# A macaron layer on one core: stages and shared units placed anew, four sequences normalised at the start

## The chip, the cores and the metric

The kernel runs on one core of a Trainium2 chip. TensorE (PE) multiplies, VectorE (DVE), ScalarE (ACT) and GpSimd (POOL) do the rest, SyncE (SP) issues most transfers; each engine has one queue of instructions, worked in order, and they meet by semaphores. The metric is the device time of one execution in microseconds, the median of several.

## The reference

Four sequences of 512 tokens, 128 wide, go through half a feed-forward layer, sliding-window attention and half a feed-forward layer, each on the layer norm of what came before:

```python
x = x + 0.5 * ffn(_layernorm(x))      # a
x = x + attn(_layernorm(x))           # per sequence; 8 heads of 16, window 32, a sink
x = x + 0.5 * ffn(_layernorm(x))      # b, same weights as a
# ffn: softmax over 8 experts, the 2 best kept and scaled to sum 1
#   out  = sum over the 2 experts of  w_e * (gelu(x @ W1[e] + b1[e]) @ W2[e] + b2[e])
#   out += gelu(x @ sW1 + sb1) @ sW2 + sb2          # the shared expert; F = 512
```

## The kernel before, in words

The tokens are two halves, A (sequences 0 and 1) and B (2 and 3). Phase 0 is the first feed-forward layer for A, phase 1 for B, phase 2 the second layer for A, phase 3 for B. Of every phase there are eight *shared units* (S0 to S3: two sequences g by four blocks c of 128 hidden columns, 512 tokens each) and 23 *routed units* or tiles (R0 to R3: 128 places for tokens of one expert each). A unit has a first product into the PSUM tile z, a gelu on ACT, and two steps later (`LAG`) a second product into y. `ORDER` (L41) gives their sequence: S0, R0, R1, S1, R2, S2, R3, S3.

Every engine runs a loop over steps n, one unit per step: PE the first product of unit n and the second of unit n - 2; ACT the gelu of n and `rows_out` (L824), which copies a tile's result to `ysb`; POOL `give_back` (L445, an indirect DMA that scatters a tile's result to DRAM, at step n + 3) and `gather` (L433, an indirect DMA that fetches the 128 rows of a tile, seven tiles ahead); SP `copy_weights` (L366), which copies the chosen expert's first weights to `w1_tile`, three tiles ahead and a ring of four. All other stages stand in hand-written tables (`PE_AT`, `ACT_AT`, `DVE_AT`, `POOL_AT`, `SP_AT`): a stage's number is the step at whose end its engine issues it, in order of the numbers. A stage whose input is late holds all that is behind it on its engine. `B0` = 36 and `B1` = 63 are the steps at which attention of A and of B begins.

Routing of a phase is a chain over all engines: `statistics` and `shift` (DVE), `inv_std` (POOL: rstd), `normalized` and `pre_hi` (ACT), `pre_lo` (DVE); `store_rows` (SP, L358) puts the normalised rows into DRAM as two float16 halves; `turn_tokens` and `logits` (PE), `pick_experts` (DVE), `positions` (PE), `place_pairs` (DVE, L1071), which ends with each tile's expert `te`; `tell_slots` (PE), `know_rows` (DVE, L1109). Then gathers may start, no earlier than step `KNOWN`, and `turn_rows` (PE) and `evict_rows` (ACT) turn two gathered tiles into `xgt`. When the last eight give-backs of a phase have landed, `load_y` (SP, L379) fetches the results by token, and `combine` (DVE, L1125) adds them to x by their gates; only then is the half ready for attention or for the store.

Attention of a sequence is again a chain: statistics, transposes (`att_tr`, L678), queries, keys and values, `split`, scores, `smax` (L1196), `exp`, transposed probabilities (`pt`), `pv`, `pv_norm`, `proj`, `xadd` (L1237). It runs between tiles, A's inside R1 and B's inside R2.

At the start ACT and DVE normalise sequences 0 and 1; sequences 2 and 3 follow at steps 10 to 13, inside R0. The routed weights W1 are split into two float16 parts: the high part by ACT (`split_hi`), the low part by DVE (`split_lo`, L1148) at steps 2 and 4.

Of the kernel before, what the change touches and what calls it, by code (L numbers as in the profile page):

```python
# [29 lines left out]
def units_of(part, ph):  # L30
    if part == "S":
        return [Unit(ph, False, g, c) for g in range(2) for c in range(4)]
    return [Unit(ph, True, i, 0) for i in range(RT)]
# [5 lines left out]
R0 = [UNITS.index(Unit(ph, True, 0, 0)) for ph in range(4)]  # L39
S0 = [UNITS.index(Unit(ph, False, 0, 0)) for ph in range(4)]  # L40

LAG = 2

# [5 lines left out]
def routed_no(ph, i):  # L49
    return ROUTED.index(R0[ph] + i)  # L50


def attention_at(table, base, first):

    return {(name, first + b) + tuple(rest): base + at for name, steps in table.items()
            for (b, *rest), at in steps.items()}
# [3 lines left out]
PE_ATT = dict(att_tr={(0,): 2.1, (1,): 3.1}, qk={(0,): 3.5, (1,): 5.5}, v={(0,): 3.6, (1,): 5.6},  # L60
              scores={(0, 0): 6.1, (0, 1): 6.2, (1, 0): 9.1, (1, 1): 9.2},
              pt={(0, 0): 10.5, (0, 1): 10.7, (1, 0): 13.5, (1, 1): 13.7},
              pv={(0, 0): 11.5, (0, 1): 11.7, (1, 0): 14.5, (1, 1): 14.7}, proj={(0,): 12.8, (1,): 16.1})
ACT_ATT = dict(att_xn={(0,): 0.6, (1,): 1.6}, att_hi={(0,): 2.1, (1,): 3.1}, qk32={(0,): 3.5, (1,): 5.5},
               exp={(0,): 9, (1,): 12},
               pt32={(0, 0): 10.5, (0, 1): 10.7, (1, 0): 13.5, (1, 1): 13.7})
DVE_ATT = dict(att_stats={(0,): 0.1, (1,): 0.3}, att_lo={(0,): 2.1, (1,): 3.1},
               split={(0,): 3.5, (1,): 7.5}, vals={(0,): 3.7, (1,): 5.7},
               smax={(0, 0): 6.1, (0, 1): 6.2, (1, 0): 9.1, (1, 1): 9.2},
               pv_norm={(0, 0): 11.5, (0, 1): 11.7, (1, 0): 14.5, (1, 1): 14.7}, xadd={(0,): 12.8, (1,): 16.1})  # L70
POOL_ATT = dict(att_pow={(0,): 0.2, (1,): 0.4}, xres={(0,): 2, (1,): 3})

B0, B1 = R0[0] + RT + 5, S0[1] + 9


def half_at(att, phase, rest):

    out = dict(rest)
    for h, base in enumerate((B0, B1)):
        out.update(attention_at(att, base, 2 * h))  # L80
        for (name, *arg), at in phase.items():
            if name in ("stats", "lo", "xn", "pow"):
                out[(name, 4 + 2 * h + arg[0])] = base + at
            else:
                out[(name, 2 + h, *arg)] = base + at
    return out
# [17 lines left out]
ACT_AT = half_at(ACT_ATT, {("xn", 0): 13.9, ("xn", 1): 16.9, ("tanh",): 20.05}, {
    ("xn", 2): 10.6, ("xn", 3): 11.6, ("tanh", 0): 2.7, ("tanh", 1): 16, ("w_hi",): 19.2})
POOL_AT = half_at(POOL_ATT, {("pow", 0): 12.9, ("pow", 1): 16.2}, {("pow", 2): 10.1, ("pow", 3): 10.2})
SP_AT = half_at({}, {("rows",): 17.6}, {
    ("rows", 0): -1, ("rows", 1): 14, ("attention",): 0, ("load_y", 0): B0 - 2, ("load_y", 1): R0[1] + RT + 3,
    ("load_y", 2): R0[2] + RT + 3, ("store", 0): S0[2] + 8, ("store", 1): S0[2] + 11})
SPLIT_HI_AT = {e: e // 2 for e in range(8)}  # L110
SPLIT_LO_AT = {e: 2 + 2 * (e // 4) for e in range(8)}

ROWS_AHEAD, WEIGHTS_AHEAD = 7, 3
KNOWN = [4, 22, B0 + 22, B1 + 22]
# [25 lines left out]
def macaron_kernel(nc, x_in, sink_in, wq_in, bq_in, wk_in, bk_in, wv_in, bv_in, wo_in, bo_in,  # L140
# [22 lines left out]
    with ExitStack() as ctx:  # L163
# [170 lines left out]
        def _(sp):  # L334
# [79 lines left out]
            for e in range(E):  # L414
                load_w(e)
# [974 lines left out]
```

## Time and profile before

| | |
|---|---|
| three runs | 413.89, 415.49, 416.33 us; median 415.49 |
| the profiled execution | 414.37 us, span of its instructions 412.6 us |
| mean granted TensorE clock | 0.897 of full speed |
| busy | PE 313.8 us, weight loads 275.4, ACT 238.2, POOL 203.7, DVE 172.8 |
| chain that ended last | PE 39%, DVE 26%, issue 10%, POOL 10%, ACT 7%, DMA 7% |

The profile counts an engine as busy while an instruction runs. Matmuls are pipelined, so that a busy PE need not be at its peak. No engine is busy for the whole span, and the chain that ended last changes engine all the time: the question is in each stretch which engine the others wait for.

### The profile page before, as it was taken

Reading aid. Unit: us, or ns where it says so; the run is one execution under the profiler, and the core shown is the slowest. Engines: PE = TensorE matmul, PEld = TensorE weight load, DVE = VectorE, ACT = ScalarE, POOL = GpSimd, SP = SyncE. Lnnn points to the kernel's source line nnn. Section 1 sums busy time; section 2 is a strip of 40 time slices with the busy share of each in tenths; the row PEclk is TensorE's granted clock in tenths of the full one; section 3 lists DMA queues with packets and bytes.
Section 4 is the critical chain, followed back from the end, with each engine's and each line's share of the span. In section 5 each row is a group of like instructions: output and inputs, shape, how many; then the busy total and the mean of one; then the engine's idle time right before and its main releaser. Section 6 shows DMA issues by size and latency. Waiting matters only on the chain.

```text
span 412.6 us, 10771 instructions
## 1 busy us (share of the span) xinstructions
PE 313.8 (76%) x3599; PEld 275.4 (67%) x3599; DVE 172.8 (42%) x624; ACT 238.2 (58%) x666; POOL 203.7 (49%) x221
## 2 busy tenths in 40 slices
PE   0744949599747778899549669879967699987992
PEld 0433949599647557889437657668867479976981
DVE  5893435600016367535472545864436522000004
ACT  5631587466744858596413388586955147856740
POOL 5006167777763876030405267550724175777610
PEclk9985969889996899998787959999997699989998
DMA  8924316446443244211133223241322066645241
GB/s 252 332 60 135 104 52 226 130 126 207 160 147 137 90 130 125 66 54 52 52 108 135 73 72 123 88 121 55 84 88 95 8 200 210 219 154 157 97 123 51
DMA packets 39172, 50.51 MB, mean 122 GB/s; under 512 B 5760, under 2 KB 23246, under 8 KB 39120
## 3 DMA queue, kind: packets, MB, share of 16 engines
q1 hardware_dynamic: 33152, 37.72, 26.7%
q0 software_dynamic: 5888, 12.07, 11.2%
q8 instruction: 32, 0.52, 0.5%
q14 instruction: 20, 0.16, 0.1%
q10 hardware_dynamic: 80, 0.03, 0.0%
HBM read 16.32 MB, written 9.18 MB: 62 GB/s over the span
## 4 chain that ended last, share of the span: by engine, by line
PE 39%; DVE 26%; issue 10%; POOL 10%; ACT 7%; DMA 7%; SPq 0%; DVEq 0%; ACTq 0%; POOLq 0%
PE y L562 9%; PE y L577 5%; POOL yd L450 4%; POOL xg L442 4%; PE m L741 4%; PE z L526 3%; DVE x L1135 3%; PE z L528 3%; PE z L527 3%; DVE mx L1196 2%; DVE stage L1171 2%; DMA xg<-xr,from_row 2%; DVE stats L1003 2%; POOL rstd L431 2%; DVE at_lane L1096 2%
## 5 line engine op out<-in xcount | busy, mean ns | idle before, releaser
L816 ACT ACTIVATE h<-z,w_tile 128x128 f32<-128x128 f32 x368 | 104.9, 370 | 37.7 <-PE z L528 35.4
L450 POOL DMA_INDIRECT yd<-ysb,to_row x92 | 92.0, 1000 | 63.4 <-ACT ysb L829 45.2
L442 POOL DMA_INDIRECT xg<-xr,from_row x92 | 90.3, 982 | 61.3 <-issue 35.0
L562 PE MATMUL y<-w,h 128*128 x736 | 110.4, 297 | 0.0
L562 PEld LDWEIGHTS y<-w,h 128*128 128x128 f32 x736 | 98.4, 207 | 1.3 <-issue 0.6
L526 PE MATMUL z<-xgt,w_tile 128*128 128x128 f16 x368 | 70.7, 227 | 22.6 <-issue 8.1
L528 PE MATMUL z<-xgt,w_tile 128*128 128x128 f16 x368 | 71.1, 228 | 0.0
L527 PE MATMUL z<-xgt,w_tile 128*128 128x128 f16 x368 | 71.0, 228 | 0.0
L526 PEld LDWEIGHTS z<-xgt,w_tile 128*128 128x128 f16 x368 | 37.6, 102 | 28.6 <-issue 27.2
L870 ACT ACTIVATE xgt<-m 128x512 f16<-128x512 f16 (+1 forms) x48 | 27.8, 578 | 31.9 <-PE m L623 27.1
L821 ACT ACTIVATE h<-z,sb 128x512 f32<-128x512 f32 x32 | 21.9, 688 | 39.7 <-PE z L599 39.6
L431 POOL TENSOR_TENSOR rstd<-ve,half 128x4 f32<-128x4 f32 x12 | 12.4, 1031 | 65.6 <-DVE ve L1010 65.6
L1041 DVE SCALAR_TENSOR_TENSOR x<-y,x 128x512 f32<-128x512 f32 x8 | 5.5, 691 | 93.2 <-PE y L582 93.2
L849 ACT ACTIVATE xn<-x,nmr,rstd 128x128 f32<-128x128 f32 x48 | 19.8, 495 | 33.0 <-DVE nmr L1015 18.7
L577 PEld LDWEIGHTS y<-w,h 128*128 128x128 f32 x256 | 35.7, 205 | 4.6 <-issue 1.4
L528 PEld LDWEIGHTS z<-xgt,w_tile 128*128 128x128 f16 x368 | 37.8, 103 | 0.0
L527 PEld LDWEIGHTS z<-xgt,w_tile 128*128 128x128 f16 x368 | 37.5, 102 | 0.1
L577 PE MATMUL y<-w,h 128*128 128x128 f32 x256 | 36.1, 288 | 0.0
L1135 DVE SCALAR_TENSOR_TENSOR x<-stage,s_gate,x 128x128 f32<-128x128 f32 x64 | 18.1, 347 | 36.1 <-DMA stage<-yd 35.7
L623 PE MATMUL m<-ident,xg 128*128 128x128 f16 x184 | 20.1, 224 | 13.9 <-DMA xg<-xr,from_row 11.6
L829 ACT ACTIVATE ysb<-y 128x128 f32<-128x128 f32 x92 | 26.2, 285 | 6.9 <-PE y L565 6.9
L623 PEld LDWEIGHTS m<-ident,xg 128*128 128x128 f16 x184 | 13.1, 100 | 17.0 <-issue 7.3
(199 smaller groups left out, 492.5 us busy)
## 6 DMA issues: line engine op xcount, KB each, us to landing
w_tile<-w SPq DMA_DIRECT2D x92, 258.0 KB
stage<-yd SPq DMA_DIRECT2D x8, 512.0 KB, 3.9
stage<-in_L_ffn_W_dram SPq DMA_DIRECT2D x8, 256.0 KB, 6.3
w<-in_L_ffn_W_dram SPq DMA_DIRECT2D x8, 256.0 KB, 6.1
xr<-xs SPq DMA_DIRECT2D x8, 256.0 KB, 3.3
xg<-xr,from_row POOLq DMA_INDIRECT x92, 2.6
yd<-ysb,to_row POOLq DMA_INDIRECT x92, 2.7
x<-in_L_attn_x_dram SPq DMA_DIRECT2D x4, 256.0 KB, 4.5
```

The source lines that it names most:

```text
L442: pool.indirect_dma_start(out=xg[:, r % XR, :], out_offset=None, in_=xr[ph], in_offset=bass.IndirectOffsetOnAxis(ap=from_row[:, ph, i:i + ...
L450: pool.indirect_dma_start(out=yd[ph], out_offset=bass.IndirectOffsetOnAxis(ap=to_row[:, ph, i:i + 1], axis=0), in_=ysb[:, r % YR, :], in_o ...
L526: pe.matmul(part, w[:, c, :], hi, start=(c == 0), stop=False, skip_group_check=True)
L527: pe.matmul(part, w[:, c, :], lo, start=False, stop=False, skip_group_check=True)
L528: op = pe.matmul(part, w[:, FC + c, :], hi, start=False, stop=True, skip_group_check=True)
L562: pe.matmul(to, h32[:, u % HB, c * P:(c + 1) * P], w2[:, bass.ds(e, 1), c, :].rearrange("p a d -> p (a d)"), start=(c == 0), stop=False, s ...
L577: op = pe.matmul(to[:, t * D:(t + 1) * D], h32[:, u % HB, t * P:(t + 1) * P], w2[:, SHARED, c, :], start=(c == 0 and t == 0), stop=False, ...
L623: op = pe.transpose(bank16(k)[:, at:at + P], xg[:, r % XR, part * D:(part + 1) * D], ident16[:, :])
L816: op = act.activation(h32[:, u % HB, cols], z[:, u % 2, cols], ACT.Gelu, bias=bias[:, c:c + 1], scale=1 / WS)
L829: act.activation(ysb[:, r % YR, :], y[:, Y_USE[u] % 2, 0:D], ACT.Copy).then_inc(y_used[Y_USE[u] % 2], 1)
L870: act.activation(xgt[:, q % XT, 0:n].rearrange("p t k d -> p (t k d)"), bank16(k)[:, 0:2 * n * P], ACT.Copy)\
L1135: op = dve.scalar_tensor_tensor(to, yc[:, t, k, :], s_gate[:, ph, k, t:t + 1], to, ALU.mult, ALU.add)
```

## The change

The units come in another order. S1's first half (sequence 2) stands ahead of R0, its second half inside R0 after twelve tiles; S2 stands between R1 and R2; S3's first half stands between R2 and R3 and its second half behind R3. Eight steps without a unit close the loop.

All four sequences are normalised ahead of the first unit; the rings for that have four places. Every stage has a new number in the tables (DVE's in hundredths; PE's and ACT's are now issued in two groups, one between a step's two products and one after). Attention of A begins eight tiles into R1; B's statistics, transposes, queries, keys and values stand ahead of R2's first tile, the rest in its first twelve. `pick_experts` and `place_pairs` are cut into two stages each (`gap`, `tiles`), `queries_keys32` too (`qkhi`). `statistics` and `shift` are separate stages.

The low parts of W1 move from DVE to POOL; ACT makes a scaled copy for each in place. The second-layer bias is split in nine rows, goes through DRAM, and enters the products as two rows rather than 128. W1 is loaded ahead of W2. `w1_tile` has six places, weights are copied four tiles ahead and rows gathered eight ahead; "ahead" now counts tiles and not steps.

The core of the diff:

```diff
-ORDER = [("S", 0), ("R", 0), ("R", 1), ("S", 1), ("R", 2), ("S", 2), ("R", 3), ("S", 3)]
-UNITS = [u for part in ORDER for u in units_of(*part)]
+ORDER = [("S", 0, 0, 1), ("S", 1, 0), ("R", 0, 0, 12), ("S", 1, 1), ("R", 0, 12, RT), ("R", 1, 0, RT), 
+         ("S", 2, 0, 1), ("R", 2, 0, RT), ("S", 3, 0), ("R", 3, 0, RT), ("S", 3, 1), ("none", 8)]
...
-ROWS_AHEAD, WEIGHTS_AHEAD = 7, 3
-KNOWN = [4, 22, B0 + 22, B1 + 22]
+ROWS_AHEAD, WEIGHTS_AHEAD = 8, 4
+KNOWN = [11, 31, 69, 94]
+def ahead(r, by):
+    return max(STEP[ROUTED[max(r - by, 0)]], KNOWN[UNITS[ROUTED[r]].ph])
...
+PE_AT = {
+    ('tr', 1, 0): 1.01, ('tr', 1, 1): 1.015, ('pos', 0): 3.51, ('idx', 0): 10.01, ('tr', 1, 2): 11.51,
...
+    ('xtr', 1, 3): 44.01, ('xtr', 1, 4): 45.51, ('xtr', 1, 5): 47.01, ('att_tr', 0): 49.01, ('qk', 0): 50.01,
...
+    ('tr', 2, 3): 65.515, ('logits', 2): 65.53, ('pos', 2): 67.51,
+    ('att_tr', 2): 69.51, ('att_tr', 3): 69.52, ('idx', 2): 69.53, ('qk', 2): 69.54, ('v', 2): 69.55, ('v', 3): 69.56,
+    ('qk', 3): 69.57, ('xtr', 2, 0): 69.58, ('scores', 2, 0): 71.51, ('scores', 2, 1): 71.52, ('xtr', 2, 1): 71.53,
...
+DVE_AT = {
+    ('lo', 2): 0, ('evict', 1, 0): 2.86, ('evict', 1, 1): 2.865, ('gap', 0): 3.33, ('lo', 3): 4, ('place', 0): 4.45,
+    ('tiles', 0): 9.39, ('gates', 0): 10.02, ('final', 0): 10.76, ('wo',): 11.02, ('masks',): 11.09,
...
+    ('gates', 1): 14.63, ('place', 1): 19.13, ('tiles', 1): 22.75, ('final', 1): 31.59, ('comb', 0, 0): 44.42,
+    ('comb', 0, 1): 45.37, ('att_stats', 0): 46.6, ('att_stats', 1): 47.37, ('att_shift', 0): 48.12,
...
+    ('lo', 5): 65.45, ('evict', 2, 2): 65.71, ('evict', 2, 3): 65.715, ('pick', 2): 66.16, ('comb', 1, 0): 67.61,
+    ('comb', 1, 1): 69.01, ('att_stats', 2): 69.11, ('att_stats', 3): 69.18, ('att_shift', 2): 69.25,
+    ('gap', 2): 69.26, ('att_shift', 3): 69.31, ('place', 2): 69.32, ('att_lo', 2): 69.63, ('att_lo', 3): 69.66,
+    ('tiles', 2): 69.69, ('final', 2): 69.74, ('gates', 2): 69.8, ('vals', 2): 69.81, ('vals', 3): 69.86,
...
+POOL_AT = {
+    ('att_pow', 0): 47.57, ('att_pow', 1): 49.3, ('xres', 0): 52.77, ('xres', 1): 56.3, ('pow', 4): 60.77,
+    ('pow', 5): 64.19, ('xres', 2): 69.01, ('xres', 3): 69.12, ('att_pow', 2): 69.18, ('att_pow', 3): 69.25,
+    ('pow', 6): 79.95, ('pow', 7): 81.94,}
+SP_AT = {
+    ('attention',): 0, ('rows', 1): 4, ('load_y', 0): 42, ('rows', 2): 65, ('load_y', 1): 65, ('rows', 3): 84,
+    ('load_y', 2): 96, ('store', 0): 108, ('store', 1): 109, ('load_y', 3): 123, ('store', 2): 131,
+    ('store', 3): 131.5,}
...
+            def store_biases():
+                sp.wait_ge(b_hi_done, 1)
+                sp.dma_start(bd[0], b_hi[:, :]).then_inc(b_stored, 16)
+                sp.wait_ge(b_split, 1)
+                sp.dma_start(bd[1], b_lo[:, :]).then_inc(b_stored, 16)
...
             load_x(3)
+            load_w2(SHARED)
+            store_biases()
             for e in range(E):
-                load_w(e)
-            for n in range(-1, NU + LAG):
+                load_w1(e)
+            load_biases()
+            store_rows(0)
+            for e in range(E):
+                load_w2(e)
...
+            def split_lo(e):                                   # on POOL
+                pool.wait_ge(w_scaled, e + 1)
+                pool.tensor_tensor(w1_part(e, 1), w1_raw[:, e].rearrange("p (c f) -> p c f", f=P), w1_part(e, 0),
+                                   ALU.subtract).then_inc(w1_split, 1)
...
+            for n in range(NSTEP):                             # PE; ACT likewise
+                if n in UNIT_AT:
+                    first_product(UNIT_AT[n])
+                extras(n, 0)
+                if n - LAG in UNIT_AT:
+                    second_product(UNIT_AT[n - LAG])
+                extras(n, 1)
...
+                act.activation(w1_part(e, 0), w1_raw[:, e].rearrange("p (c f) -> p c f", f=P), ACT.Copy, scale=WS)
+                act.activation(w1_raw[:, e], w1_raw[:, e], ACT.Copy, scale=WS).then_inc(w_scaled, 1)
...
             for g in range(2):                                 # ACT, ahead of its loop
                 normalized("pre", g)
                 pre_hi(g)
-            split_hi(SHARED, 0)
+            split_shared_hi()
+            for g in range(2, 4):
+                normalized("pre", g)
+                pre_hi(g)
...
+            for b in range(2):                                 # DVE, ahead of its loop
+                statistics("pre", b)
+            shift("pre", 0)
+            statistics("pre", 2)
+            shift("pre", 1)
...
+            split_biases_lo()
+            pre_lo(0)
+            statistics("pre", 3)
+            shift("pre", 2)
+            pre_lo(1)
             for q in range(4):
                 evict_tokens(0, q)
-            split_lo(SHARED, 0)
+            split_shared_lo()
             pick_experts(0)
-            split_biases_lo()
+            shift("pre", 3)
```

In steps of the new order R0 begins at 12, R1 at 39, S2 at 62, R2 at 70, S3 at 93, R3 at 97, and S3's second half at 120.

## Rows read from the trace of the kernel before

**Rows 1.** Groups by line and form: busy us, mean ns | idle before, its releasers.

```profile
L450 POOL DMA_INDIRECT yd<-ysb,to_row x92 | 92.0, 1000 | 63.4 <-ACT ysb L829 45.2 <-issue 18.1
L442 POOL DMA_INDIRECT xg<-xr,from_row x92 | 90.3, 982 | 61.3 <-issue 35.0 <-DVEq L1118 23.2 <-PE m L623 2.4
L456 POOL TENSOR_TENSOR xres<-x,bo 128x512 f32<-128x512 f32 x4 | 5.1, 1280 | 0.1
```

**Rows 2.** Stretches of 5 us: busy PE, PEld, DVE, ACT, POOL; clock, DMA share, GB/s.

```profile
30.00:35.00 5.00, 0.00 (x0) 0.00 (x0) 4.37 (x12) 0.00 (x0) 2.48 (x2) 0.50 0.05 13
...
95.00:100.00 5.00, 4.93 (x62) 4.70 (x60) 0.00 (x0) 4.39 (x17) 3.78 (x5) 1.00 0.58 205
...
120.00:125.00 5.00, 0.00 (x0) 0.00 (x0) 2.45 (x9) 0.00 (x0) 1.95 (x2) 0.82 0.91 326
...
150.00:155.00 5.00, 3.55 (x114) 2.39 (x112) 3.38 (x7) 1.18 (x4) 3.78 (x5) 1.00 0.34 105
```

**Rows 3.** Timeline of POOL: start and length in us, instruction, idle time before and releaser.

```profile
32.10 1.54 POOL L442 DMA_INDIRECT xg<-xr,from_row  x1 [23.22 <-DVEq L1118]
...
55.61 1.52 POOL L442 DMA_INDIRECT xg<-xr,from_row  x1 [0.18 <-issue]
...
115.14 0.98 POOL L450 DMA_INDIRECT yd<-ysb,to_row  x1 [0.30 <-issue]
...
303.85 1.04 POOL L431 TENSOR_TENSOR rstd<-ve,half 128x4 f32<-128x4 f32 x1 [5.32 <-DVE ve L1010]
...
329.99 1.00 POOL L442 DMA_INDIRECT xg<-xr,from_row  x1 [0.30 <-issue]
...
393.91 0.97 POOL L450 DMA_INDIRECT yd<-ysb,to_row  x1 [0.62 <-ACT ysb L829]
```

**Rows 4.** Timeline of PE, tiles' first products (L526) and an attention transpose (L678).

```profile
125.28 0.27 PE L526 MATMUL z<-xgt,w_tile 128*128 128x128 f16 x1 [6.02 <-DMA w_tile<-w]
...
128.43 0.31 PE L526 MATMUL z<-xgt,w_tile 128*128 128x128 f16 x1
...
130.87 0.61 PE L678 MATMUL m<-ident,xn 128*128 128x128 f32 x4
...
226.85 0.22 PE L526 MATMUL z<-xgt,w_tile 128*128 128x128 f16 x1
...
228.47 0.22 PE L526 MATMUL z<-xgt,w_tile 128*128 128x128 f16 x1
```

**Rows 5.** Timeline of DVE.

```profile
17.29 0.20 DVE L1060 TENSOR_SCALAR sel<-rank 128x64 f16<-128x64 f32 x1
...
194.55 0.69 DVE L1237 TENSOR_TENSOR x<-m,xres 128x512 f32<-128x512 f32 x1 [2.03 <-PE m L752]
...
209.44 0.23 DVE L1076 TENSOR_TENSOR kk<-m,c 128x64 f32<-128x64 f32 x1 [1.98 <-PE m L647]
...
217.52 0.18 DVE L1107 TENSOR_SCALAR te<-count 128x23 int32<-128x23 f32 x1
...
259.49 1.29 DVE L1196 TENSOR_REDUCE mx<-m 128x8 f32<-128x512 f32 x2 [2.55 <-PE m L599]
...
301.55 0.69 DVE L1237 TENSOR_TENSOR x<-m,xres 128x512 f32<-128x512 f32 x1 [2.47 <-PE m L752]
...
405.36 4.53 DVE L1135 SCALAR_TENSOR_TENSOR x<-stage,s_gate,x 128x128 f32<-128x128 f32 x16
```

**Rows 6.** Timeline of ACT at the start.

```profile
9.15 1.63 ACT L849 ACTIVATE xn<-x,nmr,rstd 128x128 f32<-128x128 f32 x4
...
16.16 0.69 ACT L821 ACTIVATE h<-z,sb 128x512 f32<-128x512 f32 x1 [3.14 <-PE z L599]
16.74 1.14 ACT L834 ACTIVATE w<-stage 128x512 f16<-128x512 f32 x2
```

**Rows 7.** Timeline of SP's queue.

```profile
118.71 0.96 SPq L388 DMA_DIRECT2D stage<-yd  x2
```

**Rows 8.** DMA issues by line: count, KB each, median us to landing.

```profile
stage<-yd SPq DMA_DIRECT2D x8, 512.0 KB, 3.9
```

More of the change, by code:

```diff
@@ L27, with units_of, routed_at, shared_at @@
 RT = 23
-def units_of(part, ph):
+def units_of(part, ph, *which):
     if part == "S":
-        return [Unit(ph, False, g, c) for g in range(2) for c in range(4)]
-    return [Unit(ph, True, i, 0) for i in range(RT)]
-ORDER = [("S", 0), ("R", 0), ("R", 1), ("S", 1), ("R", 2), ("S", 2), ("R", 3), ("S", 3)]
-UNITS = [u for part in ORDER for u in units_of(*part)]
-NU = len(UNITS)
-R0 = [UNITS.index(Unit(ph, True, 0, 0)) for ph in range(4)]
-S0 = [UNITS.index(Unit(ph, False, 0, 0)) for ph in range(4)]
-LAG = 2
+        return [Unit(ph, False, g, c) for g in which for c in range(4)]
+    return [Unit(ph, True, i, 0) for i in range(*which)]
+LAG = 2
+ORDER = [("S", 0, 0, 1), ("S", 1, 0), ("R", 0, 0, 12), ("S", 1, 1), ("R", 0, 12, RT), ("R", 1, 0, RT),
+         ("S", 2, 0, 1), ("R", 2, 0, RT), ("S", 3, 0), ("R", 3, 0, RT), ("S", 3, 1), ("none", 8)]
+UNITS, STEP = [], []
+NSTEP = 0
+for part, *which in ORDER:
+    added = [] if part == "none" else units_of(part, *which)
+    UNITS += added
+    STEP += range(NSTEP, NSTEP + len(added))
+    NSTEP += which[0] if part == "none" else len(added)
+NU = len(UNITS)
+UNIT_AT = {n: u for u, n in enumerate(STEP)}
+def routed_at(ph, i):
+    return UNITS.index(Unit(ph, True, i, 0))
+def shared_at(ph, g):
+    return UNITS.index(Unit(ph, False, g, 0))
 ROUTED = [u for u, unit in enumerate(UNITS) if unit.routed]
@@ L49, in routed_no @@
 def routed_no(ph, i):
[L50 to L63, printed above, removed]
@@ L71 @@
[L71 to L86, printed above, removed]
@@ L104 @@
[L104 to L109, printed above, removed]
+    return ROUTED.index(routed_at(ph, i))
@@ L694, in values @@
                 bank_free(pe, k)
+                moved(pe, USE[("att_tr", b)])
+                if b == 0:
+                    pe.wait_ge(aw_ready, 1)
                 for j in range(HS):
@@ L963, in _ @@
                 pre_hi(g)
-            split_hi(SHARED, 0)
-            act.wait_ge(b_loaded, 4 * 16)
-            act.wait_ge(dve_made, 2)
-            act.activation(wb2[0:64, :, :], b_raw[:, :, :], ACT.Copy).then_inc(b_hi_done, 1)
-            for n in range(NU + LAG):
-                if n < NU:
-                    gelu(n)
-                if n >= LAG and UNITS[n - LAG].routed:
-                    rows_out(n - LAG)
+            split_shared_hi()
+            for g in range(2, 4):
+                normalized("pre", g)
+                pre_hi(g)
+            for n in range(NSTEP):
+                if n in UNIT_AT:
+                    gelu(UNIT_AT[n])
+                extras(n, 0)
+                if n - LAG in UNIT_AT and UNITS[UNIT_AT[n - LAG]].routed:
+                    rows_out(UNIT_AT[n - LAG])
                 for e, at in SPLIT_HI_AT.items():
                     if at == n:
-                        split_hi(e, e + 1)
-                extras(n)
+                        split_hi(e)
+                extras(n, 1)
         @block.vector
@@ L1295, in extras @@
                         pick_experts(*arg)
+                    if name == "gap":
+                        chosen_gap(*arg)
                     if name == "place":
                         place_pairs(*arg)
+                    if name == "tiles":
+                        tile_experts(*arg)
                     if name == "final":
@@ L1336, in _ @@
             dve.tensor_copy(identb[:, :], ident[:, :]).then_inc(dve_made, 1)
-            for g in range(2):
-                statistics("pre", g)
-            for g in range(2):
-                shift("pre", g)
-            numbers()
+            for b in range(2):
[3 more added lines that the diff above has]
+            shift("pre", 1)
             dve.wait_ge(gate_hi_done, 1)
```

262 lines of the change are left out of this document (146 added, 116 removed).

## The prediction

> **What bounds the kernel now.** I read the totals by line first. POOL issues 92 gathers and 92 give-backs at 0.98 and 1.00 us [rows 1]; with the 0.30 us gap that stands before nearly every one (115.14 and 393.91 are such rows, [rows 3]) a routed tile costs POOL 2.57 us, against 1.62 on PE at full clock (226.85 to 228.47, [rows 4]). So I took the stretches next. At 95 to 100 us POOL is busy 3.78 of 5 us, which is all that the gaps leave, while DVE does nothing [rows 2]: a block of routed tiles runs at POOL's pace wherever POOL has tiles in hand. But 184 such instructions are only 236 us. The rest is time in which POOL has nothing to issue, and its own rows say where [rows 3]: until 32.10 for the first index (the gap there is 23.22 us); between the ninth gather and 55.61, where two rstd instructions for half B stand ahead of the gathers; around 120 to 125, where PE and ACT do nothing [rows 2]; then the slow stretch of attention. PE's rows mark the same places: a tile at 125.28 waited 6.02 us for its weight copy, sequence 0's first attention transpose is at 130.87, R2's first product at 226.85 [rows 4]. DVE's rows give the chains: sequence 1's residual at 194.55, sequence 2's first maximum at 259.49, sequence 3's residual at 301.55 [rows 5].
>
> So the kernel is seven stretches end to end. I price each in the new order, counting from the span's start.
>
> **The change, part by part.** *Opening to the first gather (before 32.10).* ACT now does four normalisations (1.63 us and a copy of some 0.6, [rows 6]) ahead of the first gelu, and the last needs a DVE shift that stands behind the first selection. Selection ended at 17.49 [rows 5]; DVE has one more statistics ahead of it, so 18.5. The first gelu comes at 18.5 + 2.2 = 20.7, not 16.16 [rows 6]; behind it on ACT wait all gelus, and for them PE from its third unit on. Steps 0 to 3 then hold one gelu (0.69) and four copies of 0.57 where two stood (1.14 for two, [rows 6]): 3.0 us a step, against 1.6 for PE. Gelu 4 starts at 32.7. PE takes five more steps of 1.6 until unit 7 is done, 40.7; the expert list, moved behind the addition of that unit, takes 1.1 and the rows 0.6: first gather at 42.5. It is 10.4 late, and against that four more shared units (6.2 us of PE) and half B's tokens are out of the way. The eight low halves moved from DVE to POOL cost 1.28 each by the nearest POOL row of that size [rows 1]: 10.2, in POOL's idle 23 us [rows 3], ending near 34. Were they 2.3 each they would reach the gather. Bounds of this stretch: 36 (the shift is not late) to 50 (PE at half clock).
>
> At nothing I put: the bias in two rows instead of 128 (as many columns in the product), its way through DRAM and the weight loads behind it on SP (ten microseconds before ACT wants them), half A's row store behind those loads (its gathers start 20 us later), two residuals and two rstd on POOL ahead of R2's gathers (4.7 us in its wait for the index), the rings of 6 and 8 and the copies four tiles ahead. Without that cover a late weight load would delay ACT one for one; I allow 0 to +2 together, and down to -2 for fewer waits of SP.
>
> *To sequence 0's transpose (before 130.87).* What the old order lost to the two rstd instructions is gone, but POOL started later. Ahead of R0's last give-back stand 33 gathers and 23 give-backs: 42.5 + 0.6 + 55 x 1.285 = 113.8, against 115.14 [rows 3]. The load of y waits for it as before (issued 3.57 later, 118.71, [rows 7]; landed 3.9 after, [rows 8]). Both combines (4.53 for two, [rows 5]) now precede the statistics, and POOL reaches its rstd only behind 67 of its instructions, at 129.2. With 1.05, a shift of 0.2 and 1.63 on ACT the transpose is at 132. So the removed stall is given back: what is late next is POOL's queue, and PE still stalls, at step 46, since the load of y stands ahead of the weight copy on SP. Its tile waits till about 125, like the one at 125.28. Bounds 125 to 139.
>
> *Attention of 0 and 1 (130.87 to 194.55: 63.7).* The stages keep their sequence, and each sequence its chain of waits between PE, ACT and DVE, with as many steps around it (46 to 62, before 36 to 52). Half-step places save a tile's wait here and there; against that, waits of ACT (transposed rows, the exponent) now stand ahead of rows_out. I take 63, the row of before: 195. Bounds 50 (the shorter chain below) to 76 (three more tiles at the price under *Slower*).
>
> *To R2's first product (before 32.3 after the residual).* S2 covers it instead of S1. On DVE two combines (4.53) and two statistics (1.6 each: 303.85 less the residual's end at 302.24) now stand between selection and placing. DVE waited 1.98 for the positions [rows 5], and that goes. 32.3 + 7.7 - 2 = 38: 233. Placing itself is 209.44 to 217.70. Bounds 33 to 46. It is 6 us later than 226.85, but with all of S0 to S2 behind it and with attention 2 and 3 already normalised and projected.
>
> *R2 to sequence 3's residual.* Here lies the gain. Before, 32.6 us pass from R2's first product to sequence 2's first maximum (226.85 to 259.49), since combines, statistics and projections come inside R2. Now they lie in the routing wait. From that maximum to the residual's end it is 42.8 (259.49 to 302.24), and the order there is much the same: with some 2.5 for the scores, 45, against 75.4. 278. Bounds 38 to 56.
>
> *To R3's first gather.* 27.8 before (302.24 to 329.99). The chain is the same, its units now R2's last tiles and half of S3: 27, so 305. Bounds 24 to 33.
>
> *R3 to the end (before 82.6).* POOL needs 46 x 1.285 = 59, and the last give-back of R2 stands behind eight new gathers; the load of y waits for that, and the copies of R3's fifth tile wait behind the load. That idles POOL some 4 us, as it idled before. The last give-back is issued at T + 64; 3.5 to the load, 3.9 to land, 4.53 for the combines, 2.7 to store (the combines end at 409.89 and the span at 412.6): 79. 305 + 79 = 384. Four of S3's units fewer stand at the end. Bounds 75 to 85.
>
> The profiled execution is 414.37 for a span of 412.6, so 1.77 lies around it: 385.8. The median shown is 1.1 above it: **387**.
>
> **Where the skill weighs in.** The clock was 0.50 at 30 to 35, where PE stood, and 1.00 at 150 to 155, where PE was busy 3.55 of 5 [rows 2]; a tile at the lower level took 3.15 (125.28 to 128.43) against 1.62 [rows 4]. I took the opening at full clock. The Trainium skill (TensorE: Matmul & The Clock Gate, Part 1) says that the throttled clock is the default state and that activity releases it. That speaks against an opening in which PE works half of each step: by the rule it and the steps behind it would run at 1.2 GHz, by the row at 2.4.
>
> **Rivals.**
> *Chain shorter (20%).* DVE is busy 3.38 of 5 us at 150 to 155 [rows 2]; that share of 63.7 is 43 us of work for a pair of sequences, with some 5 to get in, 48. If half-step places let it run without waits, the two attention stretches lose 15 and 8: 364. For it: that share. Against: the old order kept its waits at the same stages.
> *Half clock (10%).* PE at 1.2 GHz in the opening: six steps of 1.5 more, 9, and about as much again when it comes late out of R1's and R2's waits, less what POOL hides: 401. For it: the low level after every stall, 0.50 at 30 to 35; against it: 1.00 at 150 to 155 with PE busy 3.55 of 5 [rows 2].
> *The new waits eat the gain (4%).* The wait in S2 and the fifth tile of R3 each cost 12 more, since a load of y behind POOL's backlog holds SP and with it every weight copy: 411 to 415.
> *Slower (6%).* In-order queues jam in attention: a stage that now sits in the first half of a step holds ACT, so the gelu behind it, so PE's next tile, so POOL. Place: steps 49 to 62 and 70 to 81. Price: a tile that meets such a wait takes 5 to 6 us where 1.62 would do, 4 more; the sum leaves 28 us of gain, so from seven further such tiles it is lost, and with ten it is 427. For it: the wait of 6.02 at 125.28, and POOL's 5.32 before the rstd at 303.85 [rows 3, 4]. Against: only two or three stages changed their order.
>
> **How the numbers follow.** My forecast has 60%, its own range 374 to 400. The ends 364 and 406 leave about 9% out on either side: they take in the faster rival, the clock rival, and the stretch bounds, which rarely fall together. Half a percent, 2 us, is what a measurement can tell here. Faster: 0.60 + 0.20 + 0.10 + 0.01 = 0.91; within it 0.03, the rest of the third rival; slower 0.06.
>
> **What would show it.** First gather near 42 and no POOL gap at rstd; a PE stall ended by a weight copy near 118 to 125; first transpose near 132; a PE gap of over 10 us ended by placing just ahead of R2; under 50 us from R2's first product to the last residual. If that last is above 70, the main step is wrong; if the transpose comes near 120, POOL's queue was not the limit.

## The result, and the profile after

The changed kernel takes 404.07 us (median of 4 runs, 402.87 to 406.75) where the kernel before took 415.91 beside it (4 runs, 413.89 to 419.62): a ratio of 0.971, 95% interval 0.963 to 0.980. Some runs of a kernel take over 1.5% longer than its fastest; ratios leave these out, while the times given are medians of all. The change is faster, as forecast, but by 2.9% and not by the 6.9% of the 387 us. The profiled execution has a span of 405.0 us (412.6 before) at a mean granted clock of 0.915 (0.897).

Read by the prediction's own seven stretches (lengths in us; for the kernel before and after, and for the unedited kernel in a second profile, taken beside the later experiments):

| stretch | before | forecast | after | after, second profile |
|---|---|---|---|---|
| start to R0's first gather | 32.1 | 42.5 | 41.6 | 41.8 |
| to sequence 0's transposition | 98.8 | 89.5 | 94.4 | 93.2 |
| to sequence 1's residual | 63.7 | 63 | 60.4 | 60.4 |
| to R2's first product | 32.3 | 38 | 42.1 | 42.0 |
| to the end of sequence 3's residual | 75.4 | 45 | 47.5 | 47.5 |
| to R3's first gather | 27.8 | 27 | **38.2** | **38.7** |
| to the end of the span | 82.6 | 79 | 80.8 | 82.1 |

The forecast of the spans is 384, the measured one 405: 21 us, of which 11.2 lie in one stretch that the change was expected to leave as it was, the way to R3's first gather. These are the rows behind the middle columns, from the timeline of the changed kernel (start and length in us, engine, line, instruction; in brackets the idle time before it and what ended that); they answer to [rows 3 to 5].

```profile
41.60 1.17 POOL L498 DMA_INDIRECT xg<-xr,from_row  x1 [9.21 <-DVEq L1204]
...
127.09 0.27 PE L590 MATMUL z<-xgt,w_tile 128*128 128x128 f16 x1 [4.46 <-DMA w_tile<-w]
...
136.01 0.63 PE L742 MATMUL m<-ident,xn 128*128 128x128 f32 x4 [0.21 <-ACT xn L922]
...
196.40 0.69 DVE L1322 TENSOR_TENSOR x<-m,xres 128x512 f32<-128x512 f32 x1 [1.53 <-PE m L819]
...
238.48 0.22 PE L590 MATMUL z<-xgt,w_tile 128*128 128x128 f16 x1 [0.74 <-ACT xgt L942]
...
285.31 0.69 DVE L1322 TENSOR_TENSOR x<-m,xres 128x512 f32<-128x512 f32 x1 [2.82 <-PE m L819]
...
324.21 0.98 POOL L498 DMA_INDIRECT xg<-xr,from_row  x1 [0.38 <-issue]
```

The large step held: from R2's first product to the end of sequence 3's residual it is 47.5 us where it was 75.4. Sequence 2's first maximum shows that it is the step meant: it now comes 5.1 us behind R2's first product, not 32.6, and the 42.4 us from there to the end are the 42.8 of before.

```profile
243.60 1.29 DVE L1281 TENSOR_REDUCE mx<-m 128x8 f32<-128x512 f32 x2 [0.67 <-PE m L663]
```

Then the same timeline shows where 11 us went, between the residual at 285.31 and R3's gather at 324.21:

```profile
286.18 0.84 PE L687 MATMUL m<-ident,xg 128*128 128x128 f16 x12
...
287.61 1.41 POOL L487 TENSOR_TENSOR rstd<-ve,half 128x4 f32<-128x4 f32 x1 [0.30 <-DVE ve L1090]
...
289.48 0.27 PE L687 MATMUL m<-ident,xg 128*128 128x128 f16 x2 [2.45 <-DMA xg<-xr,from_row]
...
294.10 0.40 PE L687 MATMUL m<-ident,xg 128*128 128x128 f16 x2 [4.35 <-DMA xg<-xr,from_row]
...
294.89 0.26 PE L590 MATMUL z<-xgt,w_tile 128*128 128x128 f16 x1 [0.39 <-issue]
...
296.37 1.14 ACT L884 ACTIVATE h<-z,w_tile 128x128 f32<-128x128 f32 x4 [7.66 <-PE z L592]
298.63 1.64 ACT L922 ACTIVATE xn<-x,nmr,rstd 128x128 f32<-128x128 f32 x4
...
300.96 0.69 DVE L1104 TENSOR_TENSOR xs<-xn,xs 128x512 f16<-128x512 f32 x1 [11.75 <-ACT xs L933]
```

The last rstd is done at 289.0, so ACT could normalise sequence 3 then. It does so at 298.63. On ACT's queue the gelu of step 82 stands ahead of it; that waits for TensorE's first product of step 82 (294.89); and ahead of that, in TensorE's queue, stand four row transpositions (`xtr` of pairs 6 to 9, all behind step 81). Three pairs are turned without a wait, twelve products at 286.18. The fourth, pair 9, waits for the gathers of its two tiles in turn (2.45 and 4.35 us). The thirteenth tile of R2 needs pair 6 alone: it waits for rows that the nineteenth and twentieth will need.

### The profile page after: what moved, and what is told of

Read it like the earlier page. It is cut to its first block, busy times and chain, and to the rows that moved or that the text cites. A ratio compares the mean times of both kernels' runs of the same rounds, so it can differ in the third digit from the quotient of the medians.

```text
span 405.0 us, 10771 instructions
## 1 busy us (share of the span) xinstructions
PE 325.6 (80%) x3591; PEld 277.1 (68%) x3599; DVE 167.2 (41%) x615; ACT 245.9 (61%) x674; POOL 212.1 (52%) x228
## 4 chain that ended last, share of the span: by engine, by line
PE 46%; POOL 15%; DVE 11%; issue 11%; DMA 10%; ACT 6%; SPq 1%; DVEq 0%; POOLq 0%; ACTq 0%
PE y L626 15%; POOL xg L498 8%; POOL yd L506 6%; DMA xg<-xr,from_row 6%; PE z L590 5%; PE m L808 4%; PE z L592 3%; PE z L591 3%; PE y L629 2%; DVE x L1221 2%; PE y L641 2%; PE m L796 2%; PE m L687 1%; PE m L819 1%; DMA x<-in_L_attn_x_dram 1%
## 5 line engine op out<-in xcount | busy, mean ns | idle before, releaser
L626 PE MATMUL y<-w,h 128*128 x736 | 107.4, 292 | 0.0
L626 PEld LDWEIGHTS y<-w,h 128*128 128x128 f32 x736 | 96.0, 202 | 1.9 <-issue 0.3
L641 PEld LDWEIGHTS y<-w,h 128*128 128x128 f32 x256 | 35.6, 207 | 3.5 <-issue 0.6
L942 ACT ACTIVATE xgt<-m 128x512 f16<-128x512 f16 (+1 forms) x48 | 26.9, 584 | 16.6 <-PE m L687 15.4
L687 PE MATMUL m<-ident,xg 128*128 128x128 f16 x184 | 18.4, 226 | 15.7 <-DMA xg<-xr,from_row 14.4
L687 PEld LDWEIGHTS m<-ident,xg 128*128 128x128 f16 x184 | 11.5, 100 | 20.1 <-DMA xg<-xr,from_row 12.1
L629 PE MATMUL y<-wb,ones 2*128 x92 | 20.9, 227 | 0.0
```

The lines of the kernel that those rows point to most:

```text
L626: pe.matmul(to, h32[:, u % HB, c * P:(c + 1) * P], w2[:, bass.ds(e, 1), c, :].rearrange("p a d -> p (a d)"), start=(c == 0), stop=False, s ...
L629: pe.matmul(to, ones16[0:2, :], wb2[:, bass.ds(e, 1), :].rearrange("p a d -> p (a d)"), start=False, stop=True, skip_group_check=True).the ...
L641: op = pe.matmul(to[:, t * D:(t + 1) * D], h32[:, u % HB, t * P:(t + 1) * P], w2[:, SHARED, c, :], start=(c == 0 and t == 0), stop=False, ...
L687: op = pe.transpose(bank16(k)[:, at:at + P], xg[:, r % XR, part * D:(part + 1) * D], ident16[:, :])
L942: act.activation(xgt[:, (ph * PAIRS + q) % XT, 0:n].rearrange("p t k d -> p (t k d)"), bank16(k)[:, 0:2 * n * P], ACT.Copy)\
```

## The experiments

Ratios are to the kernel before, run beside each. Twelve profiles of kernels that leave attention of A untouched show its stretch (sequence 0's transposition to sequence 1's residual) at either 60.4 to 61.5 us (six) or 56.4 to 57.9 (six), with one order of instructions. They fall apart by TensorE's granted clock. Cut into pieces of 5 us from the transposition on, each of the six long ones has a piece at 0.50 to 0.73 in its first 45 us, and none of the short ones has a piece below 1.00 there. These are two windows of the unedited kernel (60.4 us), then the same of the first kernel of experiment 8 (56.4 us; busy us of PE, PEld, DVE, ACT, POOL; clock, DMA share, GB/s):

```profile
140.00:145.00 5.00, 4.87 (x25) 3.46 (x26) 0.69 (x1) 4.95 (x13) 2.03 (x2) 0.66 0.21 73
175.00:180.00 5.00, 5.00 (x44) 4.81 (x44) 2.13 (x8) 4.89 (x10) 0.30 (x1) 0.69 0.02 5
```

```profile
140.00:145.00 5.00, 4.63 (x123) 3.92 (x121) 1.88 (x4) 5.00 (x15) 2.03 (x2) 1.00 0.24 82
175.00:180.00 5.00, 5.00 (x53) 4.69 (x50) 2.23 (x11) 4.04 (x15) 2.00 (x2) 1.00 0.05 15
```

That the low clock makes those stretches long is likely, since TensorE is busy 4.87 and 5.00 of these 5 us, but nothing here tests it, and why it fell in one execution and not in another is not shown. So I compare stretches and timed ratios, not the ends of single profiles.

**The unedited kernel again.** 

> The changed kernel once more, unedited, as a yardstick on the same chip for the three others. Every theory: span 402 to 406, ratio to before 0.965 to 0.975; the block of phase 0's routed tiles, 2 to 3 us longer in the first profile than in those of two edits that leave it alone, comes out as in those: sequence 0's transposition at 133 to 134 instead of 136.0.

Measured: 405.89 us, ratio 0.970 (0.963 to 0.977), span 405.7. The transposition comes at 134.98, later than the 133 to 134 expected. From the first gather it takes 93.2 us, against 94.4 in the first profile and 91.7 to 93.4 in six profiles of kernels that are edited only behind it: that stretch varies by up to 2.7 us with one program.

**1. Two of the four pairs later.**

```diff
 PE_AT
-    ('xtr', 2, 8): 81.53, ('xtr', 2, 9): 81.54,
+    ('xtr', 2, 8): 83.51, ('xtr', 2, 9): 85.01,
 ACT_AT
-    ('xevict', 2, 8): 81.53,
+    ('xevict', 2, 8): 83.51,
```

> Two of the four row transpositions that stand bunched on TensorE ahead of the thirteenth routed tile of phase 2 (pairs 8 and 9) move behind tiles 13 and 15, with pair 8's eviction on ScalarE. Theory 'bunch': the 11 us by which the last-but-two stretch came out too long are TensorE's wait for gathers that those two pairs need (4.35 us at 294.10, 2.45 us at 289.48), through gelu(82) to the normalisation of sequence 3 (ready 289.05, ran 298.63). Then that normalisation runs at 289 to 291, phase 3's first gather falls from 324.2 to 315 to 317, and the span from 405 to 396 to 398 (ratio to before about 0.955). Rival 'pace': the gathers and scatters on GpSimd (2.6 us a pair) hold the tiles anyhow and the wait comes back at tiles 14 to 18, or the routing chain on VectorE stands on the tiles behind: normalisation earlier, but first gather at 321 to 324 and span 402 to 405 (0.97).

Measured: 402.9 us, ratio 0.968 (0.961 to 0.975), span 401.8. Timeline of this kernel:

```profile
283.85 0.69 DVE L1322 TENSOR_TENSOR x<-m,xres 128x512 f32<-128x512 f32 x1 [2.82 <-PE m L819]
...
288.54 1.63 ACT L922 ACTIVATE xn<-x,nmr,rstd 128x128 f32<-128x128 f32 x4
...
301.37 0.37 PE L687 MATMUL m<-ident,xg 128*128 128x128 f16 x2 [2.75 <-DMA xg<-xr,from_row]
...
304.23 0.23 DVE L1130 TENSOR_SCALAR lg<-m 128x64 f32<-128x64 f32 x1 [6.28 <-PE m L663]
...
320.27 0.98 POOL L498 DMA_INDIRECT xg<-xr,from_row  x1 [0.38 <-issue]
```

The normalisation runs 4.7 us behind the residual's start instead of 13.3: the cause named above is right for that wait. (Of the two pairs only pair 9 had waited: the 2.45 and 4.35 us are both its own.) But the stretch only falls from 38.2 us to 35.7. The next rows show why: the logits stand on TensorE behind pairs 10 and 11, whose last gather lands at 301.37, and DVE waits 6.28 us for them. The figures are nearly the rival's, the cause is not: it is a second bunch.

**2. The second half of that chain alone, and both halves.** The second edit puts everything of phase 3's routing ahead of what it stood behind:

```diff
 PE_AT
-    ('tr', 3, 2): 86.51, ('tr', 3, 3): 86.515, ('xtr', 2, 10): 86.53, ('xtr', 2, 11): 86.54,
-    ('logits', 3): 87.01, ('pos', 3): 89.01, ('idx', 3): 93.51,
+    ('tr', 3, 2): 84.52, ('tr', 3, 3): 84.525, ('logits', 3): 85.515, ('pos', 3): 87.51,
+    ('xtr', 2, 10): 88.51, ('xtr', 2, 11): 89.51, ('idx', 3): 91.51,
...
-KNOWN = [11, 31, 69, 94]
+KNOWN = [11, 31, 69, 92]
```

(with the two evictions beside their pairs, `tanh` of phase 3 at 90.01, `pick` and `gap` of phase 3 at 87.1 and 87.5, and in the run alone pair 9's eviction at 83.51.) Alone:

> The second half of the routing edit alone: the logits, the counting product, the product of the places and phase 3's gathers ahead, row pairs 10 and 11 later; pairs 8 and 9 stay bunched ahead of the thirteenth tile. Theory 'two waits in series': the normalisation of sequence 3 still runs 13 us behind the residual (298), only the wait behind it goes: selection at 303 to 305 (311.5 unedited, 295.4 with both halves), phase 3's first gather at 314 to 317, span 397 to 400 (ratio 0.958 to 0.963). Rival 'second wait alone': the first bunch hides behind the chain; selection at 295 to 298, gather at 306 to 309, span 390 to 393 (0.95). Rival 'first wait alone': no change, gather at 321 to 324, span 403 to 406.

With the edit of experiment 1:

> With the spread rows of the first experiment, and now the whole routing chain of phase 3 placed ahead of what it waited for: on TensorE the second pair of token transpositions behind tile 14, the logits behind tile 15, the counting product behind tile 17, the product of the places behind tile 21; row pairs 10 and 11 two tiles ahead of their use instead of six; on GpSimd the gathers of phase 3 two steps earlier. Theory 'bunch': what was won at the normalisation was lost again at pairs 10 and 11 (2.75 us for a gather at 301.37, the logits at 304 behind them). Then the selection ends at 297 to 300 (306.7 in the first experiment, 312.1 in the changed kernel), phase 3's first gather comes at 309 to 312 (320.3, 324.2), 27 us behind sequence 3's residual as in the kernel before, and the span ends at 392 to 396 (ratio 0.945 to 0.95). Rival 'pace': GpSimd's gathers and scatters, 2.57 us a tile, keep phase 2's last tiles where they are; gather not before 316, span 398 or more (0.96).

Measured alone: 401.51 us, ratio 0.967 (0.962 to 0.972), the stretch 34.1 us. Both: 396.42 us, ratio 0.951 (0.946 to 0.957), the stretch 26.1. Timeline of the kernel with both:

```profile
280.29 0.69 DVE L1322 TENSOR_TENSOR x<-m,xres 128x512 f32<-128x512 f32 x1 [2.82 <-PE m L819]
...
284.99 1.64 ACT L922 ACTIVATE xn<-x,nmr,rstd 128x128 f32<-128x128 f32 x4
...
292.94 0.22 DVE L1130 TENSOR_SCALAR lg<-m 128x64 f32<-128x64 f32 x1 [2.55 <-PE m L663]
...
307.12 0.98 POOL L498 DMA_INDIRECT xg<-xr,from_row  x1 [0.52 <-issue]
...
328.84 0.27 PE L590 MATMUL z<-xgt,w_tile 128*128 128x128 f16 x1 [4.71 <-DMA w_tile<-w]
```

Against the 38.7 us of the unedited kernel one half gives 3.0, the other 4.6, both 12.6. Neither is enough alone. With the first half the normalisation runs 8.6 us sooner, but 5.6 of them are lost again behind it, at pairs 10 and 11 and on the way to the counting. With the second half the logits come 3.8 us sooner behind the normalised rows, but those are as late as before, 13.0 us behind the residual. In the two unedited profiles pairs 10 and 11 had waited for gathers 0.27 us or not at all: what the second half takes away there is no wait for rows, but the late place of the stages themselves. The timed ratios tell neither half alone from no edit (0.968 and 0.967 against 0.970); they do tell both.

26.1 is the 27 of the forecast: the price was right for a chain that nothing stands ahead of. GpSimd's pace, the rival, is refuted for this stretch. The last stretch is 83.8 us, not 82.1, so 1.7 of the 12.6 are lost again there. R3's fifth tile still waits 4.71 us for its weights (328.84).

**3. The load of y later.** `load_y` of phase 2 from step 96 to 106, its combination from 104.3 to 114.3, the two stores to 118 and 119.

> On SyncE the load of phase 2's results goes from ahead of the copy of phase 3's fifth weight tile to ten steps later, with the combination behind it and the two stores of the first sequences. Theory 'held copy' (as the prediction had it): the 7.3 us ahead of phase 3's fifth tile shrink to 2 to 3, GpSimd's idle time there (some 4 us) goes, and the stretch from phase 3's first gather to the end falls from 80.8 to 76 or 77: span 400 to 402. Rival 'paid elsewhere': the same wait returns where the load now stands or GpSimd's pace has absorbed it; the stretch stays at 80 to 82, span 403 to 406; if the late combination and stores run into the last ones, 83 and more.

Measured: 400.29 us, ratio 0.961 (0.955 to 0.966); the last stretch 78.3 us against 82.1. R3's fifth tile, from the unedited kernel; then the fourth and fifth from this one:

```profile
343.34 0.27 PE L590 MATMUL z<-xgt,w_tile 128*128 128x128 f16 x1 [5.36 <-DMA w_tile<-w]
```

```profile
335.15 0.31 PE L590 MATMUL z<-xgt,w_tile 128*128 128x128 f16 x1
...
337.20 0.23 PE L590 MATMUL z<-xgt,w_tile 128*128 128x128 f16 x1
```

In the unedited kernel the tile waits 5.36 us for weights whose copy stands on SyncE behind the load; with the load later it waits for nothing: 2.05 us from the fourth tile (335.15) to the fifth instead of 7.30. "Held copy" is right, in size too: the stretch gives 3.8 us where 3.8 to 4.8 were expected.

**4. The shared units back behind R1.** `ORDER` has `("R", 0, 0, RT), ("R", 1, 0, RT), ("S", 1, 1)` again; every stage keeps its place beside the same unit.

> The four shared units of phase 1's second sequence leave phase 0's routed tiles (12 of 23 done) and stand behind phase 1's routed tiles again, ahead of phase 2's shared units; all later stages keep their places beside the same units. Theory 'own time': in phase 0 the units cost their own 6.7 us (77.1 to 83.8), as TensorE paces there: the first transposition of attention comes at 129 to 130 (from 136.0), sequence 1's residual at 189 to 190 (196.4); behind it they cost 6.7 us again ahead of the logits of phase 2: phase 2's first product at 237 to 239, the end at 404 to 405 (ratio 0.97). Rival 'free filler': in phase 0 another engine paces and the units stand in waits; taken out, the transposition stays at 134 to 136, residual 196, phase 2's first product at 244 to 245, the end at 410 to 412 (0.985 to 0.99).

Measured: 411.08 us, ratio 0.989 (0.982 to 0.997). Inside R0 the units cost little: without them gather to transposition takes 90.5 us, with them 91.7 to 94.4 in eight profiles, so 1.2 to 3.9 more where their own time is 6.7. Behind R1 they cost 9.4: 51.4 us instead of 42.0 from the residual to R2's first product. "Free filler" holds for the time (410 to 412 and 0.985 to 0.99 were its forecast), but the units are cheap and not free: the transposition came at 131.86, between its 134 to 136 and the 129 to 130 of "own time". By the ratios (0.989 against 0.970 and 0.971) this part of the change is worth some 7 to 8 us, give or take 4. The windows of the unedited kernel (columns as above) point to why: from 60 us on GpSimd is busy 7.6 of 10, which with its gaps is all it can be [rows 2, 3].

```profile
50.00:60.00 10.00, 9.42 (x88) 7.82 (x87) 2.00 (x8) 5.10 (x18) 5.66 (x6) 0.74 0.34 111
60.00:70.00 10.00, 10.00 (x124) 9.06 (x122) 3.57 (x19) 8.40 (x29) 7.63 (x8) 1.00 0.56 189
70.00:80.00 10.00, 8.92 (x86) 7.34 (x83) 4.20 (x18) 6.47 (x20) 7.56 (x9) 1.00 0.52 178
```

**5. More of it.** So the other four units too: `("S", 0, 0, 1), ("R", 0, 0, 6), ("S", 1, 0), ("R", 0, 6, 12), ("S", 1, 1)`, the routing of phase 0 ahead of them.

> The four shared units that phase 1 has in the opening go into phase 0's routed tiles too, behind the sixth; the routing of phase 0 (counting product behind unit 1, product of the places, rows) stands ahead of the first routed tile at the end of phase 0's own shared units. Theory 'filler': a block of routed tiles runs at GpSimd's pace, shared units inside it cost next to nothing (taking four out of it gave back only 1 to 2 us of 6.7). Then the first gather is at 37 to 39, phase 0's first product at 40 to 43 (47.4), sequence 0's transposition at 128 to 130, the span at 398 to 401 (ratio 0.955 to 0.96). Rival 'own time': the first product is as early, but the units cost their 6.2 us inside the block: transposition at 133 to 136, span 402 to 406 (0.97).

Measured: 413.25 us, ratio 0.989 (0.982 to 0.997); first gather at 38.64, first product at 44.30, but the transposition at 142.0. Its windows:

```profile
50.00:60.00 10.00, 7.75 (x87) 6.79 (x86) 7.80 (x37) 4.23 (x15) 3.86 (x4) 0.84 0.29 89
60.00:70.00 10.00, 10.00 (x90) 8.17 (x90) 1.13 (x6) 6.17 (x18) 6.85 (x7) 0.99 0.35 120
70.00:80.00 10.00, 10.00 (x121) 8.99 (x119) 3.94 (x18) 6.93 (x21) 4.47 (x5) 1.00 0.29 91
```

My theory falls here, and the rival's 133 to 136 with it. GpSimd has no backlog yet: it is busy 15.2 of 30 us (20.9 in the unedited kernel), and waits 4.83 and 4.45 us for a tile's result. TensorE is busy all the time from 60 to 80 us. From the first product to the transposition it is 97.7 us where it was 87.3, so the units cost more than their own 6.2. Not all of that need be theirs, since the edit also puts phase 1's transpositions and logits between the first tiles. The two experiments together suggest that a filler is cheap only where another engine already has work in hand.

**6. Phase 2's routing ahead of attention 2 and 3.** `gap` and `place` of phase 2 at 67.5 on DVE, `idx` ahead of `att_tr` on PE, four gathers one step earlier.

> Phase 2's routing on VectorE (gap, places, tiles, rows) goes ahead of the combination of phase 1 and of the statistics of attention 2 and 3, its product on TensorE ahead of their transpositions, and four of its gathers ahead of the residuals on GpSimd. Theory 'attention sets phase 2': the first gather falls from 232.5 to 222 to 224, phase 2's first product from 238.5 to 229 to 231, but the statistics and all of attention 2 and 3 come 8 to 13 us later, sequence 3's residual at 286 to 296, and the end at 405 to 414 (ratio 0.975 to 0.995). Rival 'the start of the tiles sets it': the tiles that go ahead fill the waits of attention, the residual comes at 276 to 280, the end at 395 to 399 (0.955).

Measured: 410.55 us, ratio 0.985 (0.977 to 0.994). Timeline:

```profile
223.84 1.00 POOL L499 DMA_INDIRECT xg<-xr,from_row  x1 [23.25 <-issue]
...
234.31 1.09 PE L743 MATMUL m<-ident,xn 128*128 128x128 f32 x4 [13.71 <-ACT xn L923]
...
288.92 0.69 DVE L1323 TENSOR_TENSOR x<-m,xres 128x512 f32<-128x512 f32 x1 [2.81 <-PE m L820]
```

The gather comes 7.6 us earlier (231.4 in the unedited kernel), but R2's first product 6 later, at 243.7: TensorE stands 13.71 us at attention's transpose, which is ahead of it in the queue. The residual is 3.6 and 4.7 us later than in the two unedited profiles. Of the theory the late residual and the end came true, the early first product (229 to 231) did not: in this order attention's transposes set it. In the unedited kernel routing does, for the product follows the first gather by 6.0 us there, as in the opening (5.8).

**7. The opening.** The counting product of phase 0 behind unit 1, the product of the places behind unit 6.

> In the opening TensorE's counting product of phase 0's routing goes from behind shared unit 3 to behind unit 1, the product of its places from unit 10 to unit 6, and VectorE's tile table, rows and gates follow it. Theory 'late stages': the first gather falls from 41.6 to 34 to 36, phase 0's first product from 47.4 to 43 to 44 (TensorE's shared units end at 42), all that follows comes 3 to 4 us earlier, the end at 401 to 402 (ratio 0.962). Rival 'units and weights': TensorE's units and the copies of the weights hold the first tiles as long as before; first gather at 35 but first product 46 to 47.5, the end at 404 to 406 (0.97).

Measured: 402.96 us, ratio 0.968 (0.962 to 0.974): not told apart from no edit. First gather at 38.66, but the first product at 48.22: behind unit 6 the product of the places held TensorE 2.28 us (the 3.5 that the last expectation below names is no figure of this trace).

**8. Together.** First the edits of 2 (both halves) and 3; then these with the opening, the product of the places now behind unit 8.

> The routing chain of phase 3 ahead of the rows it stood behind, and the load of phase 2's results behind phase 3's first ten tiles, together. Theory 'two stretches, two waits': they lie one behind the other, so their gains add: first gather of phase 3 at 306 to 308, the wait of 4.7 us for the fifth tile's weights gone, the stretch to the end 79 to 80 (83.8 with the first edit alone), span 385 to 388, ratio to before 0.94 to 0.945. Rival 'same wait': the fifth tile then waits for GpSimd's backlog instead of the weights; stretch 82 to 84, span 389 to 391, ratio 0.95.

> The same with the opening's routing of phase 0 earlier (counting product behind shared unit 1, product of the places behind unit 8, two units later than in the fourth experiment, where TensorE stood 3.5 us for it). Theory 'gathers set the first block': the first gather comes at 37 to 39 instead of 41.7, and GpSimd, which paces the block, ends it 2 to 3 us earlier: sequence 0's transposition at 130 to 132, span 383 to 386 (ratio 0.935 to 0.94). Rival 'first tiles set it': TensorE's shared units end at 41 to 42 and the first product stays at 47, the transposition at 133 to 135; span as without it, 385 to 388.

Measured: 392.18 us, ratio 0.936 (0.932 to 0.939), and with the opening 386.92 us, ratio 0.929 (0.927 to 0.932): the best of all. The ratio of the first is better than its theory and its rival had it, though its profiled span (391.4) is near the rival's. The opening gives its 3 us now: first gather 38.44, transposition 131.00 (41.52 and 134.92 without). Of the late load's 3.8 us the profile of the first shows less, a last stretch of 82.9 after 83.8, though its ratio fell: the fifth tile no longer waits, but a later one waits 3.32 us for a gather:

```profile
352.92 0.39 PE L687 MATMUL m<-ident,xg 128*128 128x128 f16 x2 [3.32 <-DMA xg<-xr,from_row]
```

There GpSimd's pace is the next limit, as that run's rival had it: from 310 to 350 us it is busy 7.56 to 7.81 of every 10.

## Why the prediction was wrong

**The step that failed** is "To R3's first gather": "The chain is the same, its units now R2's last tiles and half of S3: 27, so 305. Bounds 24 to 33." It measured 38.2. I checked the chain's own stages and left out what stands between them in each queue, though the new tables give six of R2's twelve row pairs (four behind step 81, two behind 86) places ahead of stages of that chain. Experiments 1 and 2 move those pairs and the stages behind them and get 26.1, with 4.9% off the kernel before instead of 2.9%. The mechanism is the one of my rival "Slower": a stage that holds its engine in order. I had put it in steps 49 to 62 and 70 to 81; it sat at 82, with a late place behind step 86 next in line.

**Mis-sized terms.** *R2's first product*, 38 forecast, 42.1 measured. DVE's two combines and two statistics took nearly what I said (212.3 to 220.6, 8.3 for 7.7), and its wait for the positions (1.98) did go. But 1.4 us came in ahead of the combines, a wait for the last product of S2 and the addition of its result, which I had left out: from selection to counting it is 11.0 us against 3.2 before, 7.8 more and not 5.7. Another 2.8 come ahead of the selection. There rstd stands on GpSimd behind a give-back that waited for ACT's copy of a tile (2.4), and the normalisation behind a gelu of S2 (0.4). Not tested by itself.

```profile
200.14 0.97 POOL L506 DMA_INDIRECT yd<-ysb,to_row  x1 [11.07 <-ACT ysb L897]
201.13 1.04 POOL L487 TENSOR_TENSOR rstd<-ve,half 128x4 f32<-128x4 f32 x1
...
211.66 0.69 DVE L1121 SCALAR_TENSOR_TENSOR x<-y,x 128x512 f32<-128x512 f32 x1 [0.79 <-PE y L646]
212.27 5.54 DVE L1221 SCALAR_TENSOR_TENSOR x<-stage,s_gate,x 128x128 f32<-128x128 f32 x16
...
221.87 0.22 DVE L1159 TENSOR_TENSOR kk<-m,c 128x64 f32<-128x64 f32 x1
```

*The transposition*, 89.5 forecast, 94.4 and 93.2 measured: R0's last give-back has the 55 instructions ahead of it that were priced, 33 gathers and 22 give-backs, but comes at 117.51 and not 113.8. GpSimd paces the block only from 60 us on. At 50 to 60 it was busy 5.2 and 5.7 of 10 in the two profiles of this kernel, 6.5 in the one of experiment 2 with both halves, where the stretch took 91.7. There lies what the rival "Half clock" named, in another place than I looked: the granted clock was 0.68, 0.74 and 0.98 in these three, with one program, after TensorE had waited for the first gather. In the five other profiles with this program it was 0.89 to 0.93 and the stretch 91.9 to 93.4, so the clock goes with the two longest and does not explain all of it. *Sequence 3's residual* 47.5 for 45, *the tail* 80.8 for 79: inside their bounds.

**What held.** The opening (41.6 for 42.5), ACT's pace there, the stall of step 46 by a weight copy behind the load of y (4.46 us at 127.09), the fifth tile of R3, attention of A (60.4 for 63, and 56.4 to 57.9 where the clock did not fall), and the main gain, from 75.4 to 47.5, by having B's projections in the routing wait. Experiment 6 bears the place out: with the routing first, attention and the residual come later. That the last kernel of experiment 8 meets the forecast's 387 is partly chance: its opening gained 3 us that were no part of it, and its profile has the short attention of A (56.4).

## What to carry to other kernels

In hand-placed queues check every stage of a critical chain against what stands directly ahead of it, on each engine it passes, and ask whether that needs anything late: a transposition issued early "to be ahead" holds all behind it. Two such places in series must be mended together: alone they gave a quarter and a third of the gain here. Fill a block with other work where a third engine already has a backlog; without one it cost more than its own time here.

## What the runs showed of the hardware

TensorE's granted clock differed between executions of one program in one stretch: 0.50 at 50 to 56 us in the changed kernel, the lower of its two levels, and 0.96 there in experiment 2; the six long and six short stretches of attention of A above are another case. And in the opening the granted clock reads 1.00 from 15 us on, yet products of one size come 0.43 us apart at first and 0.21 later, as at the lower and the higher of its levels (1.2 and 2.4 GHz). I had priced the opening at the higher. Windows and timeline of the changed kernel:

```profile
15.00:20.00 5.00, 3.82 (x23) 1.57 (x20) 3.82 (x11) 1.90 (x5) 0.00 (x0) 1.00 0.94 297
...
26.00:32.00 6.00, 4.64 (x39) 3.38 (x39) 4.82 (x12) 6.00 (x13) 5.22 (x5) 1.00 0.38 88
...
50.00:56.00 6.00, 5.47 (x34) 4.24 (x33) 0.36 (x1) 1.78 (x6) 4.46 (x5) 0.50 0.38 117
```

```profile
15.47 0.63 PE L662 MATMUL z<-xt,sw 128*128 128x512 f16 x1
15.90 0.63 PE L663 MATMUL z<-xt,sw 128*128 128x512 f16 x1
...
26.62 0.38 PE L661 MATMUL z<-xt,sw 128*128 128x512 f16 x1
26.83 0.38 PE L662 MATMUL z<-xt,sw 128*128 128x512 f16 x1
```

I see no time that it cost: ACT was busy all of 20 to 32 us, and TensorE waited for its gelus. A DVE subtraction of 128x16 took 1.10 us while GpSimd split weights (2.27 for two), and 0.17 in phase 2 with GpSimd idle. It ended at 31.30, as the first of the two splits did (2.27 halved, by estimate 31.25):

```profile
30.11 2.27 POOL L512 TENSOR_TENSOR w<-stage,w 128x512 f16<-128x512 f32 x2 [0.40 <-ACT stage L908]
30.20 1.10 DVE L1175 TENSOR_TENSOR start<-slot,lane 128x16 f32<-128x16 f32 x1
...
224.42 0.17 DVE L1175 TENSOR_TENSOR start<-slot,lane 128x16 f32<-128x16 f32 x1
```

Placing took 9.8 us there (26.80 to 36.61) against 7.2 in phase 2: moving the splits to GpSimd was not free for DVE. By the Trainium skill (SBUF — State Buffer, "Who interferes with whom") the port pair that DVE and GpSimd share is an exclusive lock, and a DVE instruction with two SBUF inputs contends with a GpSimd instruction that reads SBUF; these rows agree.
